# Graph network on one core: second layer with reordered tiles, products of one tile issued together, and row normalisation on ScalarE

**Profiler page.** One profiled execution on the slowest core, in us unless ns is written; L12 is line 12 of the kernel. 1 busy time (PEld: TensorE's weight loads), 2 busy tenths in 40 slices (PEclk: granted clock), 3 DMA queues, 4 the chain that ended last, 5 costly groups with the idle time before them and its releaser, 6 DMA issues.

```text
span 758.6 us, 10547 instructions
## 1 busy us (share of the span) xinstructions
PE 674.9 (89%) x3952; PEld 589.3 (78%) x3952; DVE 611.8 (81%) x1056; ACT 372.8 (49%) x603; POOL 180.2 (24%) x176
## 2 busy tenths in 40 slices
PE   6589799997999999887878978997998999899994
PEld 4579799997899888887866756886886888588883
DVE  3787968988788888888789877898888888877673
ACT  2234344533455646464577657575575553334330
POOL 3751680134013231313156000001001004600000
PEclk9699999999899999999899998999899899899998
DMA  9972003000313131313113311311311344254501
GB/s 315 381 274 78 0 6 149 1 1 1 112 56 111 56 112 57 111 57 111 56 57 91 111 56 55 111 57 55 111 55 57 112 166 132 84 193 140 192 9 49
DMA packets 36227, 74.74 MB, mean 99 GB/s; under 512 B 2769, under 2 KB 9553, under 8 KB 34129
## 3 DMA queue, kind: packets, MB, share of 16 engines
q1 hardware_dynamic: 36176, 74.07, 28.5%
HBM read 71.96 MB, written 2.10 MB: 98 GB/s over the span
## 4 chain that ended last, share of the span: by engine, by line
PE 28%; DVE 22%; issue 19%; POOL 6%; DMA 4%; ACT 4%; POOLq 0%; DVEq 0%; ACTq 0%; SPq 0%
PE PS L156 9%; PE PS L1416 8%; POOL row_dots L858 4%; DMA ring<-adjT 4%; PE PS L737 3%; PE PS L170 3%; DVE EM L1458 2%; DVE EL L1466 2%; PE PS L424 2%; DVE stats L184 1%; DVE ML L1127 1%; ACT ring L1168 1%; DVE ring L882 1%; POOL rstd L849 1%; PE PS L707 1%
## 5 line engine op out<-in xcount | busy, mean ns | idle before, releaser
L197 POOL TENSOR_TENSOR rstd<-rstd,mhalf 128x4 f32<-128x4 f32 x12 | 15.4, 1281 | 348.0 <-DVE rstd L192 348.0
L796 ACT ACTIVATE WH<-PS 128x512 fp32r<-128x512 f32 x64 | 37.9, 599 | 90.2 <-PE PS L724 90.2
L424 PE MATMUL PS<-UH,MH 128*128 128x256 f32 x256 | 76.2, 297 | 5.9 <-DVE ML L481 5.9
L1127 DVE TENSOR_TENSOR ML<-ring,MH 128x1024 fp32r<-128x1024 f32 x54 | 65.9, 1221 | 18.1 <-ACT MH L1211 17.4
L737 PE MATMUL PS<-UH,WH 128*128 128x256 f32 x256 | 75.0, 293 | 0.0
L424 PE MATMUL PS<-UL,MH 128*128 128x256 f32 x256 | 74.7, 292 | 0.0
L424 PE MATMUL PS<-UH,ML 128*128 128x256 f32 x256 | 74.6, 291 | 0.0
L737 PE MATMUL PS<-UL,WH 128*128 128x256 f32 x256 | 73.4, 287 | 0.0
L737 PE MATMUL PS<-UH,WL 128*128 128x256 f32 x256 | 73.3, 286 | 0.0
L156 PE MATMUL PS<-EH,UH 128*128 128x512 f32 x128 | 55.8, 436 | 7.0 <-DVE EL L1466 7.0
L1211 ACT ACTIVATE MH<-ring 128x1024 fp32r<-128x1024 f32 x32 | 34.0, 1061 | 56.6 <-PE PS L1416 45.4
(11 more groups left out here) (190 smaller groups left out, 2053.7 us busy)
## 6 DMA issues: line engine op xcount, KB each, us to landing
ring<-adjT SPq DMA_DIRECT2D x36, 1024.0 KB, 5.0
ring<-adj SPq DMA_DIRECT2D x16, 1024.0 KB, 4.8
A<-adjT SPq DMA_DIRECT2D x12, 1024.0 KB, 14.2
X<-x SPq DMA_DIRECT2D x4, 512.0 KB, 11.7
out<-X SPq DMA_DIRECT2D x4, 512.0 KB, 5.3
bias<-b SPq DMA_DIRECT2D x3, 128.0 KB, 4.2
A<-W_saT SPq DMA_DIRECT2D x1, 256.0 KB, 3.3
W0T_sb<-W0T SPq DMA_DIRECT2D x1, 256.0 KB, 3.6
```

The source lines that it names most:

```text
L424: last = pe.matmul(PS[:, 2 * c + i // 2, (i % 2) * D:(i % 2) * D + D], m[:, n % SLOTS0, cols], u[:, t, :], start=False, stop=(t == NT - 1 ...
L796: act.activation(WH[:, UJ * g:UJ * g + UJ, :].rearrange("p t i -> p (t i)"), PS[:, 4 + g % 2, :], ACT.Copy).then_inc(turned_high, 1)
L1127: eng.tensor_tensor(ML2[:, h % HS, :, :], raw, MH2[:, h % HS, :, :].bitcast(F32), ALU.subtract).then_inc(half_low, 1)
```

**Starting point.**

| | us |
|---|---|
| median of 3 runs | 763.98 |
| lowest and highest run | 761.74, 764.96 |
| the profiled execution | 760.34 |
| its span in the trace | 758.6 |
| busy in the span: PE, DVE, ACT, POOL | 674.9, 611.8, 372.8, 180.2 |

**Task.**

```python
def _layernorm(x, axis=-1, eps=1e-05):
    m = jnp.mean(x, axis=axis, keepdims=True)
    v = jnp.var(x, axis=axis, keepdims=True)
    return (x - m) / jnp.sqrt(v + eps)

def _L1_gnn_ref(x, adj, weight, bias, node_w, edge_w):
    NEG_BIG = -9000000000000000.0
    node_att = jax.nn.softmax(x @ node_w, axis=0)
    h = x @ edge_w
    e = h @ h.T
    e = jnp.where(adj > 0, e, NEG_BIG)
    edge_att = jax.nn.softmax(e, axis=1)
    combined_att = node_att * edge_att
    support = x @ weight
    output = adj * combined_att @ support
    return output + bias

x = _layernorm(x + _L0_gnn_ref(x, adj, L0_gnn_W, L0_gnn_b), axis=-1)
x = _layernorm(x + _L1_gnn_ref(x, adj, L1_gnn_weight, L1_gnn_bias, L1_gnn_node_w, L1_gnn_edge_w), axis=-1)
x = _layernorm(x + _L2_gnn_ref(x, adj, adj, ...), axis=-1)
x = _layernorm(x + _L3_gnn_ref(x, adj, L3_gnn_W, L3_gnn_b), axis=-1)
```

**Modification.** TensorE's order within a tile, VectorE's order, and the engine of one step change. `weigh` is cut in four parts, the first between the scores of the next tile and three together at the end. `weight_rows` becomes two halves, each with its own signal, and a transpose group waits for its half alone. VectorE takes the sums of tile t-2, not t-1, ahead of the mask bias of tile t; the scale of the rows is made earlier (`row_scale`). The normalisation x*rstd + shift is done on ScalarE, with shift = -mean*rstd from one more small operation each on VectorE and GpSimd. Tile 1 is taken out of the common order, and on ScalarE the exponential of the node logits comes behind the first `keep` copies and the first tile's exponential, not ahead of them.

```diff
--- before.py
+++ after.py
@@ -569,6 +569,7 @@
             nmax = sb(lay, "nmax", [P, 2])
             Z = sb(lay, "Z", [P, 2])
             scale1 = sb(lay, "scale1", [P, 2])
+            shift1 = sb(lay, "shift1", [P, 2])
         with ExitStack() as lay:
             ST = sb(lay, "ST", [P, 92 * P])
         arow = flat_ring[:, 0:2 * N].rearrange("p (s n) -> p s n", s=2)
@@ -671,7 +672,7 @@
 
             def load(t, s):
                 if t >= 2:
-                    sp.wait_ge(weighted, t - 1)
+                    sp.wait_ge(weighted, 2 * (t - 1))
                 sp.dma_start(arow[:, s, :], adj_rows[t, :, :])\
                   .then_inc(arow_loaded[s], 16)
 
@@ -712,43 +713,46 @@
                                         ST[:, at:at + P], ident[:, :])
                 last.then_inc(scored, 1)
 
-            def turn(t, s, g):
-
-                if g == 0:
-                    pe.wait_ge(weighted, t + 1)
+            def turn(t, g):
+
+                if g % 2 == 0:
+                    pe.wait_ge(weighted, 2 * t + g // 2 + 1)
                 if t * NU + g >= 2:
                     pe.wait_ge(turned_high, t * NU + g - 1)
                     pe.wait_ge(turned_low, t * NU + g - 1)
                 for r in range(UJ):
                     jt = UJ * g + r
                     last = pe.transpose(PS[:, 4 + g % 2, r * P:r * P + P],
-                                        S[:, s, jt * P:jt * P + P], ident[:, :])
+                                        S[:, t % 2, jt * P:jt * P + P], ident[:, :])
                 last.then_inc(turned, 1)
 
-            def weigh(t, s):
-
-                if t >= 2:
+            def weigh(t, g):
+
+                if g == 0 and t >= 2:
                     pe.wait_ge(rows_read1, t - 1)
-                for g in range(NU):
-                    pe.wait_ge(turned_low, t * NU + g + 1)
-                    for r in range(UJ):
-                        jt = UJ * g + r
-                        for n, (w, u) in enumerate(((WH, UH), (WH, UL), (WL, UH))):
-                            last = pe.matmul(PS[:, 6 + s, 0:D], w[:, jt, :], u[:, jt, :],
-                                             start=(jt == 0 and n == 0),
-                                             stop=(jt == NT - 1 and n == 2))
-                last.then_inc(summed, 1)
-
-            def tile(t, s):
+                pe.wait_ge(turned_low, t * NU + g + 1)
+                for r in range(UJ):
+                    jt = UJ * g + r
+                    for n, (w, u) in enumerate(((WH, UH), (WH, UL), (WL, UH))):
+                        last = pe.matmul(PS[:, 6 + t % 2, 0:D], w[:, jt, :], u[:, jt, :],
+                                         start=(jt == 0 and n == 0),
+                                         stop=(jt == NT - 1 and n == 2))
+                if g == NU - 1:
+                    last.then_inc(summed, 1)
+
+            def tile(t):
                 score(t, 0)
+                turn(t - 1, 0)
                 score(t, 1)
-                turn(t - 1, 1 - s, 0)
                 score(t, 2)
-                turn(t - 1, 1 - s, 1)
+                turn(t - 1, 1)
+                weigh(t - 1, 0)
                 score(t, 3)
-                turn(t - 1, 1 - s, 2)
-                turn(t - 1, 1 - s, 3)
-                weigh(t - 1, 1 - s)
+                turn(t - 1, 2)
+                turn(t - 1, 3)
+                weigh(t - 1, 1)
+                weigh(t - 1, 2)
+                weigh(t - 1, 3)
 
             for c in range(NC):
 
@@ -758,17 +762,30 @@
                 score(0, c)
             pe.wait_ge(job_act, len(jobs))
             pe.wait_ge(job_dve, len(jobs))
-            tile(1, 1)
-            tile(2, 0)
-            for g in range(1, NT // 2 - 1):
-                tile(g * 2 + 1, 1)
-                tile(g * 2 + 2, 0)
-            tile(NT - 1, 1)
+            for c in range(NC):
+                score(1, c)
+            for g in range(NU):
+                turn(0, g)
+            for g in range(NU):
+                weigh(0, g)
+            for t in range(2, NT):
+                tile(t)
             pe.wait_ge(masked, NT * NC)
             left_rows(pe, 0)
-            for g in range(NU):
-                turn(NT - 1, 1, g)
+            turn(NT - 1, 0)
+            turn(NT - 1, 1)
+            turn(NT - 1, 2)
+            weigh(NT - 1, 0)
+            turn(NT - 1, 3)
             weigh(NT - 1, 1)
+            weigh(NT - 1, 2)
+            weigh(NT - 1, 3)
+
+        def normalise_row(act, t):
+
+            act.wait_ge(roots1, 2 * t + 2)
+            act.activation(X[:, t, :], X[:, t, :], ACT.Identity, bias=shift1[:, t % 2:t % 2 + 1],
+                           scale=rstd[:, t % 2:t % 2 + 1]).then_inc(normed1, 1)
 
         def sum_dots(act, t):
 
@@ -781,10 +798,6 @@
         def _(act):
             for n in range(N_EARLY, len(jobs)):
                 job_high(act, n)
-
-            act.wait_ge(logit_gmax, 1)
-            act.activation(natt[:, :], logit[:, :], ACT.Exp, bias=small1[:, 2:3],
-                           accum_out=small1[:, 3:4]).then_inc(logit_exp, 1)
 
             def exponent(t, s):
                 act.wait_ge(max_ready, t + 1)
@@ -810,21 +823,27 @@
             for c in range(NC):
                 keep(0, c)
             exponent(0, 0)
+            act.wait_ge(logit_gmax, 1)
+            act.activation(natt[:, :], logit[:, :], ACT.Exp, bias=small1[:, 2:3],
+                           accum_out=small1[:, 3:4]).then_inc(logit_exp, 1)
             for t in range(1, NT - 1):
                 high(t - 1, 0)
                 keep(t, 0)
                 high(t - 1, 1)
                 keep(t, 1)
+                if t >= 3:
+                    sum_dots(act, t - 3)
                 high(t - 1, 2)
                 high(t - 1, 3)
                 exponent(t, t % 2)
                 keep(t, 2)
                 keep(t, 3)
-                if t >= 3:
-                    sum_dots(act, t - 3)
+                if t >= 2:
+                    normalise_row(act, t - 2)
             for g in range(NU):
                 high(NT - 2, g)
             exponent(NT - 1, 1)
+            normalise_row(act, NT - 3)
             sum_dots(act, NT - 4)
             high_half(act, 0, 0)
             high_half(act, 0, 1)
@@ -845,9 +864,12 @@
             pool.partition_all_reduce(small1[:, 4:5], small1[:, 3:4], P, RADD).then_inc(logit_sum, 1)
 
             def inverse_root(t, s):
-                pool.wait_ge(var1, t + 1)
+                pool.wait_ge(var1, 2 * t + 2)
                 pool.tensor_tensor(rstd[:, s:s + 1], rstd[:, s:s + 1], mhalf[:, 0:1],
                                    ALU.pow).then_inc(roots1, 1)
+                pool.wait_ge(roots1, 2 * t + 1)
+                pool.tensor_tensor(shift1[:, s:s + 1], shift1[:, s:s + 1], rstd[:, s:s + 1],
+                                   ALU.mult).then_inc(roots1, 1)
 
             def multiply(t):
 
@@ -858,15 +880,10 @@
                     pool.tensor_tensor(row_dots[:, g, :], X[:, t, :], GW[:, g, :],
                                        ALU.mult).then_inc(multiplied, 1)
 
-            inverse_root(0, 0)
-            inverse_root(1, 1)
-            multiply(0)
-            for g in range(1, NT // 2 - 1):
-                for s in range(2):
-                    inverse_root(g * 2 + s, s)
-                    multiply(g * 2 + s - 1)
+            for t in range(NT - 2):
+                inverse_root(t, t % 2)
+                multiply(t)
             inverse_root(NT - 2, 0)
-            multiply(NT - 3)
             low_half(pool, 0, 0, raw_half(0))
             multiply(NT - 2)
             low_half(pool, 0, 1, raw_half(1))
@@ -910,14 +927,19 @@
             def weight_rows(t, s):
 
                 v.wait_ge(exp_ready, t + 1)
-                v.tensor_tensor(S[:, s, :], S[:, s, :], arow[:, s, :], ALU.mult).then_inc(weighted, 1)
-
-            def take_rows(t, s):
+                for half in range(2):
+                    cols = slice(half * N // 2, (half + 1) * N // 2)
+                    v.tensor_tensor(S[:, s, cols], S[:, s, cols], arow[:, s, cols],
+                                    ALU.mult).then_inc(weighted, 1)
+
+            def row_scale(t, s):
 
                 steps(v.reciprocal(scale1[:, s:s + 1], Z[:, s:s + 1]))
                 steps.wait()
                 steps(v.tensor_tensor(scale1[:, s:s + 1], scale1[:, s:s + 1], natt[:, t:t + 1], ALU.mult))
-                steps.wait()
+
+            def take_rows(t, s):
+
                 v.wait_ge(summed, t + 1)
                 Xt = X[:, t, :]
                 v.scalar_tensor_tensor(out=Xt, in0=PS[:, 6 + s, 0:D], scalar=scale1[:, s:s + 1],
@@ -927,32 +949,37 @@
                 v.wait_ge(steps.semaphore, steps.base + steps.count)
                 steps(v.bn_aggr(mv[:, s, :], stats[:, s, :]))
                 steps.wait()
+                if t >= 2:
+                    v.wait_ge(roots1, 2 * t - 2)
+                v.tensor_scalar(shift1[:, s:s + 1], mv[:, s, 0:1], -1.0, None, ALU.mult).then_inc(var1, 1)
```

(64 more changed lines are left out.)

**Predicted.** VectorE was taken to set the second layer's 12.5 us tile period, and TensorE's own work to set it after the change. Tiles 10, start 3.5 and tile 1 1 us summed to 14.5 us less, 749.5 us; range 744 to 756.

**Outcome.** Slower: a run takes 0.6% more time than it did.

The changed kernel takes 766.81 us (median of 9 runs, 764.48 to 768.65) against 761.74 us for the kernel before beside it: a ratio of 1.006, 95% interval 1.0042 to 1.0079. It is slower by about 4.6 us (0.6% of 762 us); forecast were 14.5 us less. The profiled execution has a span of 765.4 us, 6.8 more than before.

What follows compares the result with a forecast made beforehand.

Steps and rivals of the forecast that it cites:

- TensorE's own work then sets the tile, for 10 us less over the tiles: Second layer's tiles: of 17.3 us between elapsed and busy TensorE time over 15 windows, some 10 us come back.
- VectorE loses two waits and a normalisation, 2.0 us a tile: Second layer's tiles: waits of 0.64 and 0.73 us and 0.74 us normalisation leave VectorE; about 0.2 us is added.
- The loop from the last scores to the first transposes costs up to 1 us a tile: Second layer's tiles: loop over mask, sums, bias and weighting stays in the new order, costing up to 1 us a tile.
- The late tiles keep the full clock: Late tiles of the second layer, before at a granted clock of 0.86, keep the full clock; no separate size given.
- The start gives 3.5 us, tile 1 another 1 us: Start of tiles: copies and first exponential about 3.5 us sooner; tile 1 with masks at once another 1 us or so.
- The hand-over to the third layer is even: Hand-over to layer three: no net change, one VectorE wait less against two normalisations more on ScalarE.
- The strongest way to the other side: ScalarE late for the split, 0.5 us more in each of 14 tiles, start hidden: about 771 us; chance of slower 0.03.

**Why the prediction was wrong.**

**The main cause.** It was forecast that the change frees VectorE of about 2 us a tile and that TensorE's own work then sets the tile, for 10 us less over the tiles. VectorE was freed, but tiles 2 to 14 took 164.16 us after and 164.51 before. The new order puts a quarter of the products of tile t-1 (12 matmuls, 1.5 us) between the third and the fourth bank of scores of tile t. These products need VectorE's first low part, which VectorE does behind its first mask, behind both halves of the weighting of the tile before. And VectorE's last mask needs the scores behind the products. So there is a loop. On VectorE it runs from the last mask over low parts, sums, mask bias, weighting, scale and first mask to the first low part, 8.94 us in the trace (from 308.78 to 317.72 us). On TensorE it runs over the product part and the last scores (1.5 and 1.4 us) with 0.2 us of handing on at either end, 3.33 us (to 321.05 us). Together that is the 12.27 us that tiles 9 to 12 took, all alike, though TensorE had less to do in the last of them (10.66 us busy for 11.39). Over tiles 2 to 14 VectorE waited 16.0 us for the last scores. With the products of a tile left in one piece behind the last scores, and all else as changed, these waits fell to 1.3 us, tiles 2 to 14 took 151.84 us and the kernel 750.50 us, ratio 0.9828 (0.9801 to 0.9854). That this is near the forecast 749.5 us is in part luck. Against before, the tiles gave 12.7 us where 10 had been forecast, the start 3.2 and tile 15 another 2.1, but the hand-over to the third layer, taken as even, lost 7.5.

**Where the steps went wrong.**

- *VectorE loses two waits and a normalisation, 2.0 us a tile.* Right in the main: both waits are gone, and a late tile took 10.95 us once the order allowed it, where 10.6 had been expected. Its busy time in a late tile fell by only 0.3 us, from 10.73 to 10.45, as the small scale took 0.50 us and not 0.16 beside GpSimd's products.
- *The loop from the last scores to the first transposes costs up to 1 us a tile.* This step failed. The loop was followed to the wrong place. The first transposes did wait, 0.41 us, but the loop that sets the tile goes on to the first low part and the product part. So the 10 us that the forecast took off the tiles became 0.35.
- *The late tiles keep the full clock.* There was little to win: before the change the twelve windows of one tile each up to 356.7 us were all at 1.00 already, and only the two from there to 381.7 us at 0.86. And tile 15 did not keep it in the changed kernel: it had a window at a granted clock of 0.50 (the 1.2 GHz level), after TensorE had idled 5.01 us. TensorE waited for the transposes' low parts while ScalarE worked through a normalisation, sums and copies that stand ahead of the high parts. With the first two high parts moved ahead of that, the wait fell to 1.52 us, the clock stayed at 1.00 (2.4 GHz) in that stretch and the kernel took 3.0 us less. The Trainium skill's page "TensorE: Matmul & The Clock Gate", section "What's actually happening", has it that the clock is the half one by default and that activity releases it; by that rule an idle engine pays twice, and the trace agrees (0.50 behind 5.01 us, 1.00 behind 1.52 us). A wait of 3.4 us earlier in the tile was followed by 0.50 in one profile and by 1.00 in another.
- *The start gives 3.5 us, tile 1 another 1 us.* The first was right: tiles 0 and 1 took 3.46 us less, and with the exponential of the logits put first again they took 24.90 us instead of 21.71. The size is rough, as the stretch took 21.71 to 23.11 us in the six profiles with the new start. Of the 1 us of tile 1 nothing shows above this spread (0.27 us).
- *The hand-over to the third layer is even.* This step failed too, and it is what turns no gain into a loss: from the third layer's first masked half to ScalarE's third copy of the left scores it took 26.17 us instead of 18.17. On VectorE the normalisation of tile 14 stood ahead of the last work of the layer. On ScalarE it stands behind a split that waits for the last sums. GpSimd waited 10.03 us for it, with root and shift ready, and everything that GpSimd still owes the third layer came later. Moving that one instruction forward gave 3.4 us (ratio 1.0016, 0.9998 to 1.0035); GpSimd still waited 5.79 us there, for ScalarE's sums of tile 13. The other 4.8 us of this stretch no run isolated. In the trace GpSimd's root of tile 15 is 2.1 us late, and its root and shift, splits and products behind that take 2.7 us longer.

**The sum.** -3.5 at the start, -0.4 in the tiles, +3.5 in tile 15 and +8.0 in the hand-over, less 0.8 elsewhere, make the 6.8 us of the profiled executions; the timed runs say 4.6. With both edits, products in one piece and the normalisation of tile 14 early, the kernel took 747.30 us, 2.1% less than before.

**The strongest way to the other side** had been named as ScalarE coming late for the split in every tile. It was not that: over tiles 2 to 14 VectorE waits 3.2 us for ScalarE, 0.4 us at most at a time. ScalarE's order did cost time, but in the last tile and at the hand-over, where its work differs from that of the tiles.

**What to carry to other kernels.**

When an engine is freed, write down the new order of two engines side by side and follow every loop once round, also through small pieces of work that were moved to fill a gap: a piece moved ahead of something that the other engine waits for lengthens the loop by itself and by its own wait. Judge the ends apart from the middle: an instruction moved to another engine takes that engine's place in line, and at a hand-over this place can be behind work that waits for the very last result. Try a change of several parts with each part's order put back; here one call in TensorE's order was worth 17.7 us.

**What the runs showed of the hardware.**

VectorE and GpSimd slow each other down, and in the tiles the change moved such work together. GpSimd's root of 128x1 took 0.55 us before, while VectorE waited for it, and 1.46 us after, where it runs beside the mask bias. VectorE's 128x1 scale took 0.16 us before and 0.50 us after, as GpSimd's products start; its four diagonals went from 0.87 to 2.27 us, now beside such products. The root before and after:

```profile
356.10 0.55 POOL L849 TENSOR_TENSOR rstd<-rstd,mhalf 128x1 f32<-128x1 f32 x1 [9.12 <-DVE rstd L930]
```

```profile
312.54 1.46 POOL L868 TENSOR_TENSOR rstd<-rstd,mhalf 128x1 f32<-128x1 f32 x1 [6.29 <-DVE rstd L955]
```

In the hand-over to the third layer a VectorE subtraction of 128x1024 with both inputs in SBUF took 3.36 us beside GpSimd's split and 1.21 us where GpSimd was idle. The four GpSimd products of tile 14 took 4.78 us after and 2.83 before; those of tile 15 ran beside VectorE in both kernels and took 5.79 and 6.23 us. The Trainium skill's page "GPSIMD Engine Reference", section "Specifications", says that GpSimd's interfaces to SBUF are shared with VectorE, with contention from VectorE instructions in a two-port mode or with two SBUF inputs. The subtraction has two such inputs, and its rows agree; no row names the mode of the mask bias and of the diagonals, which have one. I had counted these instructions at the durations that they had alone.
